# Stacking keys in two steps, one mask table, and reworked slots and second feed-forward in a four-layer gated cross-attention kernel

**Profile.** One profiled execution on the slowest core, in us unless ns is written; L12 is line 12 of the kernel. 1 busy time (PEld: TensorE's weight loads), 2 busy tenths in 40 slices (PEclk: granted clock), 3 DMA queues, 4 the chain that ended last, 5 costly groups with the idle time before them and its releaser, 6 DMA issues.

```text
span 340.7 us, 5728 instructions; the slowest of 8 cores (335.9 to 340.7 us)
## 1 busy us (share of the span) xinstructions
PE 291.3 (86%) x2194; PEld 177.2 (52%) x2194; DVE 216.9 (64%) x506; ACT 178.2 (52%) x366; POOL 115.1 (34%) x90
## 2 busy tenths in 40 slices
PE   0737879999988779988979889999989999888897
PEld 0524446666554435555634435444455557644696
DVE  5637895547236587699746554899989930335562
ACT  1550135666655404554654536999969951133372
POOL 6659265114892645223028389000000000010110
PEclk9985899999999987999997879999999999999999
DMA  6497599303000000000000000000000000592000
GB/s 152 130 218 136 126 313 311 96 28 104 3 2 0 19 2 0 2 2 2 4 2 0 0 0 2 0 0 1 1 2 0 0 2 0 168 325 89 0 4 6
DMA packets 10795, 19.17 MB, mean 56 GB/s; under 512 B 3079, under 2 KB 9523, under 8 KB 10256
## 3 DMA queue, kind: packets, MB, share of 16 engines
q1 hardware_dynamic: 10382, 17.62, 18.6%
q10 hardware_dynamic: 386, 1.19, 1.3%
HBM read 14.17 MB, written 0.05 MB: 42 GB/s over the span
## 4 chain that ended last, share of the span: by engine, by line
PE 52%; DVE 21%; ACT 10%; DMA 5%; POOL 5%; issue 4%; SPq 1%; ACTq 0%; DVEq 0%; POOLq 0%
PE psum L388 50%; DVE tops L1456 6%; ACT arena L1167 6%; DMA arena<-arena 2%; DMA M<-in_mask_rows 2%; DVE xn L1410 2%; POOL rk L1305 2%; POOL row_stat L1246 1%; DVE queries L1486 1%; POOL added L1295 1%; SPq L1950 1%; DMA pack_tokens<-in_tokens 1%; DVE mask_words L1451 1%; DVE stats L1517 1%; DVE stats L1399 1%
## 5 line engine op out<-in xcount | busy, mean ns | idle before, releaser
L1000 ACT ACTIVATE arena<-psum 121x800 f32<-121x800 f32 x40 | 33.5, 839 | 54.8 <-PE psum L388 54.7
L1246 POOL TENSOR_TENSOR row_stat<-row_stat,exponents 100x1 f32<-100x1 f32 x9 | 4.9, 546 | 129.9 <-DVE row_stat L1406 129.9
L388 PE MATMUL psum<-arena,queries 96*100 96x361 bf16 (+1 forms) x144 | 35.8, 349 | 10.6 <-DMA arena<-arena 6.5
L1451 DVE CUSTOM_DVE_ANT_0 mask_words<-psum,mask_words 100x722 bf16<-100x722 f32 x32 | 28.3, 908 | 18.8 <-PE psum L388 18.5
L388 PE MATMUL psum<-qeff,xkT 128*121 128x400 f32 (+2 forms) x104 | 36.7, 505 | 1.5 <-ACT arena L1167 1.1
L1167 ACT ACTIVATE arena<-psum,kbias,rk 121x100 f32<-121x100 f32 (+2 forms) x104 | 35.2, 446 | 4.8 <-PE psum L388 2.5
L388 PE MATMUL psum<-arena 121*9 121x100 f32 (+4 forms) x888 | 37.4, 252 | 0.0
L1305 POOL TENSOR_TENSOR rk<-n,exponents 121x16 f32<-121x16 f32 x12 | 35.1, 2929 | 1.0
L388 PE MATMUL psum<-arena,ctxn 121*128 121x400 f32 (+1 forms) x96 | 32.7, 500 | 0.0
L388 PE MATMUL psum<-queries,arena 104*121 104x200 bf16 (+3 forms) x200 | 30.8, 258 | 1.9 <-DVE queries L1486 1.4
L388 PEld LDWEIGHTS psum<-arena 121*9 121x9 f32 (+4 forms) x888 | 25.7, 97 | 12.7 <-issue 7.9
(11 more groups left out here) (382 smaller groups left out, 464.9 us busy)
## 6 DMA issues: line engine op xcount, KB each, us to landing
arena<-arena SPq DMA_DIRECT2D x24, 180.5 KB, 4.5
arena<-in_expert_W SPq DMA_DIRECT2D x2, 2048.0 KB, 14.4
pack_layer<-in_layer SPq DMA_DIRECT2D x1, 2757.0 KB, 19.0
pack_layer<-in_layer SPq DMA_DIRECT2D x1, 1810.5 KB, 11.2
ctxT<-in_ctxT SPq DMA_DIRECT2D x2, 361.0 KB, 5.5
pack_layer<-in_layer SPq DMA_DIRECT2D x1, 696.5 KB, 21.2
ctxn<-in_ctx SPq DMA_DIRECT2D x1, 665.5 KB
arena<-in_ctx SPq DMA_DIRECT2D x1, 665.5 KB
```

Of the source, the lines that this page charges most:

```text
L388: return pe.matmul(o, l, r, start=start, stop=stop, skip_group_check=True)
L1000: taken(act.activation(P3[0:CK, d % PROBS, :, :], slot(s, CK, GW), ACT.Exp))
L1246: pool.tensor_tensor(row_stat[0:T, 1:2], row_stat[0:T, 0:1], exponents[0:T, 0, 0:1], ALU.pow).then_inc(sem("deviation_inverted"), 1)
L1451: last = dve.tensor_tensor_reduce(masked[:, n % 2, :, :], slot(s, T, KQ), mask_rows[:, k0:k0 + 2 * KQ].rearrange("p (a k) -> p a k", a=2), ...
```

**Starting point.**

| what | from the profile |
|---|---|
| measured time | 340.4 us |
| the profiled execution | 342.49 us, span of its slowest core 340.7 us |
| TensorE, VectorE, ScalarE, GpSimd busy | 86%, 64%, 52%, 34% of the span |
| chain that ended last | TensorE 52%, VectorE 21%, ScalarE 10%, DMA 5%, GpSimd 5% |
| first attention, to the end of its heads | from 9.0 to about 101.9 us |
| second attention | from about 111 to 175 us |
| slots, latents up to their scores | 175 to 210 us |
| layer-2 scores, exponentials, values | 210 to 296 us |
| second feed-forward, layer 3, experts | 296 to 341 us |

**Computes.**

```python
# x: 100 tokens x 128; ctx: 1444 rows x 128; each line is one gated residual step
x = x + tanh(g_xattn[0]) * attention_16_heads_masked(layernorm(x), ctx)        # layer 0, head size 8
x = x + tanh(g_ffn[0])   * top_half_of_tokens(gelu_mlp)(layernorm(x))
x = x + tanh(g_xattn[1]) * [(1-gate) * self_attention + gate * cross_attention](layernorm(x), ctx)   # layer 1
x = x + tanh(g_ffn[1])   * slot_router(layernorm(x))     # 64 slots, top 8, softmax, one GRU step, wv, wo
x = x + tanh(g_xattn[2]) * perceiver(ctx, layernorm(x))  # layer 2: 16 heads of 64, rms-normed q and k,
                                                         # keys are layernorm(ctx) and the latents
x = x + tanh(g_ffn[2])   * ternary_mlp(layernorm(x))     # gelu, then layernorm over 512, then W_proj
x = x + tanh(g_xattn[3]) * one_head_attention(layernorm(x), own token + ctx)   # layer 3
x = x + tanh(g_ffn[3])   * experts_top2(layernorm(x))    # 8 experts
```

**Patch.** The key stacks of layer 0 are copied in two steps, the four head pairs of the first two groups first; for that the key weights and bias are permuted on the chip. The key-first mask table (a load, a GpSimd conversion) goes; the exponentials add the mask by a product of the row-first table with an identity. The load of layer 1 is split. GpSimd fills only the counting columns, and the rows of ones in pieces. Context statistics move to later steps. Three chunks' norms (of 6, 7, 8) go between the maxima of group 0 in the second attention, where there were two chunks' norms among the exponentials; three chunks instead of four are left for the slots. In the slots, wv and wo are multiplied beforehand, the exponential's argument is formed before the top 8 are marked, and GpSimd's folds wait for certain VectorE results. The latents' scale and bias move into the copy of their transpose. In the second feed-forward the layer norm's mean is taken out of the projection's weights and its inverse deviation multiplies the result. The last value half is handled by quarters; the own products of layer 3 move to GpSimd.

```diff
-    later = {("exp", 0, 0): ("context_stats", 0), ("exp", 0, 2): ("context_stats", 1), ("exp", 3, 1): ("key_mask",),
+    later = {("exp", 0, 3): ("context_stats", 0), ("exp", 0, 5): ("context_stats", 1), ("exp", 3, 1): ("key_mask",),
...
+        later = {("max", 0, 0, 0): ("slot_weights", 0), ("max", 0, 2, 0): ("slot_weights", 1),
+                 ("exp", 3, 0): ("ternary",), ("heads", 3): ("norm", NORMS_SLOTS[0], 0)}
...
+    [("max", 0, 1, 0), ("max", 0, 3, 0), ("max", 0, 1, 1), ("max", 0, 2, 1), ("max", 0, 3, 1), ("own_max", 0)]]
+SUM_PLACES = (("exp", 0, 4), ("exp", 1, 1), ("exp", 1, 4))
+NORMS0, NORMS_FFN, NORMS1, NORMS_SLOTS = range(0, 4), range(4, 6), range(6, 9), range(9, NCH)
...
-                    mm(o, identb[0:r, 0:r], bc(mask_keys[0:r, c, :], [r, GH, T], 1), stop=False)
+                    mm(o, mask_rows[:, key0:key0 + r], bc(identb[0:T, 0:T], [T, GH, T], 1), stop=False)
...
+                    elif kind == "slot_weights" and step[1] == 0:
+                        pe.wait_ge(sem("layer2_loaded"), 16)
+                        s = ring.fill(pe, step, "act")
+                        pe.transpose(bank(s, D, D), W["f1wv"], ident)
+                        for k, row in enumerate((W["lnlg"], W["lnlb"])):
+                            mm(bank(s + 1, D, D + 2)[:, D + k:D + k + 1], row[0:1, :], ones[0:1, 0:1])
+                        mm(bank(s + 1, 1, D), W["f1bv"], W["f1wo"]).then_inc(ring.full, 1)
+                    elif kind == "slot_weights":
+                        ring.after_emptied(pe, ("slot_weights", 0))
+                        s = ring.fill(pe, step, "act")
+                        mm(bank(s, D, D), slot_weights[:, :], W["f1wo"]).then_inc(ring.full, 1)
...
+                keep_clock(1 if layer else 3)
...
+            pe.wait_ge(sem("pair_halves_placed"), 1)
+            pe.wait_ge(sem("accumulators_set"), 1)
+            mm(bank(7, D, 1), pairs_halved, W["bk0"]).then_inc(sem("key_bias_drawn"), 1)
...
+            pe.wait_ge(sem("ternary_ready"), 1)
+            s = ring.fill(pe, ("proj_sums",), "dve")
+            for f in range(4):
+                m = mm(bank(s, 128, D), ones[:, :], scaled_proj[:, f, :], start=f == 0, stop=f == 3)
+            m.then_inc(ring.full, 1)
             norm(NORMS_SLOTS[0], 1)
-            norm(NORMS_SLOTS[1], 0)
             turn_tokens(3)
             ring.after_emptied(pe, ("turned", 3))
             s = ring.fill(pe, ("s_hidden",), "act")
             ring.after_emptied(pe, ("s_hidden",))
             s = ring.fill(pe, ("s_logits",), "dve")
             mm(bank(s, T, NSLOT), s_hidden, W["f1w2"]).then_inc(ring.full, 1)
...
+            norm(NORMS_SLOTS[1], 0)
             norm(NORMS_SLOTS[1], 1)
-            norm(NORMS_SLOTS[2], 0)
-            keep_clock(4)
+            keep_clock(1)
             pe.wait_ge(sem("alpha_ready"), 1)
             s = ring.fill(pe, ("s_inputs",), "dve")
             mm(bank(s, D, NSLOT), xn[:, :], s_chosen)
             mm(bank(s + 1, D, NSLOT), ones[0:T, :], s_chosen).then_inc(ring.full, 1)
             s = ring.fill(pe, ("s_turned",), "act")
             pe.transpose(bank(s, NSLOT, T), s_chosen, ident[0:T, 0:T]).then_inc(ring.full, 1)
-            keep_clock(4)
+            pe.wait_ge(sem("ternary_ready"), 1)
+            s = ring.fill(pe, ("later_bias",), "act")
+            for f in range(4):
+                m = mm(bank(s, 1, D), W["f2lnb"][:, f:f + 1], W["f2proj"][:, f * D:(f + 1) * D],
+                       start=f == 0, stop=f == 3)
+            m.then_inc(ring.full, 1)
...
-            norm(NORMS_SLOTS[2], 1)
             pe.wait_ge(sem("basis_ready"), 1)
-            s = ring.fill(pe, ("basis",), "act")
+            s = ring.fill(pe, ("basis",), "dve")
             for i in range(2):
                 m = mm(bank(s + i, D, BANK), basis[:, :], W["v2"][:, i * BANK:(i + 1) * BANK])
             m.then_inc(ring.full, 1)
+            ring.after_emptied(pe, ("slot_weights", 1))
+            s = ring.fill(pe, ("s_outputs",), "act")
+            mm(bank(s, NSLOT, D), ones[0:1, 0:NSLOT], slot_bias[:, :], stop=False)
             pe.wait_ge(sem("slots_stepped"), 1)
-            s = ring.fill(pe, ("s_values",), "act")
-            mm(bank(s, D, NSLOT), W["f1wv"], s_state).then_inc(ring.full, 1)
-            ring.after_emptied(pe, ("s_values",))
-            s = ring.fill(pe, ("s_outputs",), "act")
-            mm(bank(s, NSLOT, D), s_new, W["f1wo"]).then_inc(ring.full, 1)
+            mm(bank(s, NSLOT, D), s_state, slot_weights[:, :], start=False).then_inc(ring.full, 1)
             s = ring.fill(pe, ("s_out",), "dve")
             mm(bank(s, T, D), ones[0:1, 0:T], W["f1bo"], stop=False)
             ring.after_emptied(pe, ("s_outputs",))
             mm(bank(s, T, D), s_alphaT, s_outputs, start=False).then_inc(ring.full, 1)
-            norm(NORMS_SLOTS[3], 0)
-            pe.wait_ge(sem("ternary_ready"), 1)
-            s = ring.fill(pe, ("later_weights",), "act")
-            for f in range(4):
-                m = mm(bank(s, 1, D), W["f2lnb"][:, f:f + 1], W["f2proj"][:, f * D:(f + 1) * D],
-                       start=f == 0, stop=f == 3)
-            pe.wait_ge(sem("layer3_loaded"), 16)
-            mm(bank(s + 1, D, D + 1)[:, 0:D], W["q3T"], W["k3T"])
-            mm(bank(s + 1, D, D + 1)[:, D:D + 1], W["k3T"], W["bq3"]).then_inc(ring.full, 1)
+            norm(NORMS_SLOTS[2], 0)
+            norm(NORMS_SLOTS[2], 1)
...
+            for quarter in range(2):
+                if quarter == 0:
+                    pe.wait_ge(sem("third_quarter_shared"), 1)
+                else:
+                    ring2.after_emptied(pe, ("values2", 1))
+                for t in (4 + 2 * quarter, 5 + 2 * quarter):
+                    m = pe.transpose(bank(4 + quarter, D, 2 * T)[:, t % 2 * T:(t % 2 + 1) * T],
+                                     values2[:, t * D:(t + 1) * D], ident[0:T, 0:T])
+                m.then_inc(sem("late_quarters_turned"), 1)
+                if quarter == 0:
+                    s = ring2.fill(pe, ("out2",), "dve")
+                    mm(bank(s, T, D), ones[0:1, 0:T], W["bo2"], stop=False)
+                    ring2.after_emptied(pe, ("values2T", 0))
+                    for t in range(4):
+                        mm(bank(s, T, D), values2T[:, t, :], W["out2"][:, t * D:(t + 1) * D], start=False, stop=False)
...
-            keep_clock(8)
+            keep_clock(4)
...
-            keep_clock(10)
-            pe.wait_ge(sem("hidden2_normalised"), 1)
-            s = ring.fill(pe, ("hidden2T",), "act")
+            s = ring.fill(pe, ("bias2",), "dve")
+            mm(bank(s, T, D), ones[0:1, 0:T], bias_row2[:, :]).then_inc(ring.full, 1)
+            for half in range(2):
+                ring.after_emptied(pe, ("hidden2", half))
+                s = ring.fill(pe, ("hidden2T", half), "act")
+                for f in (2 * half, 2 * half + 1):
+                    m = pe.transpose(bank(s, 128, 2 * T)[:, f % 2 * T:(f % 2 + 1) * T], hidden2[:, f * 128:(f + 1) * 128],
+                                     ident[0:T, 0:T])
+                m.then_inc(ring.full, 1)
+            s = ring.fill(pe, ("ffn2",), "dve")
             for f in range(4):
-                m = pe.transpose(bank(s, 128, BANK)[:, f * T:(f + 1) * T], hidden2[:, f * 128:(f + 1) * 128], ident[0:T, 0:T])
-            m.then_inc(ring.full, 1)
-            s = ring.fill(pe, ("ffn2",), "dve")
-            mm(bank(s, T, D), ones[0:1, 0:T], bias_row2[:, :], stop=False)
-            ring.after_emptied(pe, ("hidden2T",))
-            for f in range(4):
-                m = mm(bank(s, T, D), hidden2T[:, f, :], scaled_proj[:, f, :], start=False, stop=f == 3)
+                if f % 2 == 0:
+                    ring.after_emptied(pe, ("hidden2T", f // 2))
+                m = mm(bank(s, T, D), hidden2T[:, f, :], scaled_proj[:, f, :], start=f == 0, stop=f == 3)
...
+            act.copy(pairs_halved.rearrange(halves, a=2, b=4), by_pair_half(ident))
+            act.copy(keys0_weights[:, :].rearrange(halves, a=2, b=4), by_pair_half(W["k0"])
+                     ).then_inc(sem("pair_halves_placed"), 1)
...
-            act.dma_start(mask_keys_in[0:CK, :, :], A["mask_keys"]).then_inc(sem("mask_keys_loaded"), 16)
...
-            taken(act.copy(xkT[:, S2:S2 + T], bank(s, D, T)))
+            taken(act.activation(xkT[:, S2:S2 + T], bank(s, D, T), ACT.Identity, scale=latent_affine[:, 0:1],
+                                 bias=latent_affine[:, 1:2]))
...
-                taken(act.activation(hidden2[:, half * F0 // 2:(half + 1) * F0 // 2], bank(s, T, F0 // 2), ACT.Gelu))
+                taken(act.activation(hidden2[:, half * F0 // 2:(half + 1) * F0 // 2], bank(s, T, F0 // 2), ACT.Gelu,
+                                     scale=row_stat[0:T, 1:2]))
...
-            pool.memset(Vo.rearrange("p s c h d -> p (s c h d)"), 1.0)
-            pool.memset(own_Vo.rearrange("p h d -> p (h d)"), 1.0).then_inc(sem("value_ones_set"), 1)
```

(129 more changed lines are left out.)

151 lines of the change are left out of this document (90 added, 61 removed).

**Forecast.** No single engine was taken to bound the kernel (TensorE busy 86%); time goes stage by stage. 340.4 - 6 - 2 - 5 - 3.5 - 1 - 1.2 = 321.7, with new waits 323 us, range 317 to 331.

**Outcome.** The edit saved 4.6% of the run time.

The kernel took 324.76 us (median, 323.57 to 326.31) where the kernel before took 340.34 us: a ratio of 0.9541, 95% interval 0.9497 to 0.9585. The forecast was 323 us, 317 to 331.

What follows compares the result with a forecast made beforehand.

Steps and rivals of the forecast that it cites:

- the start: Before the first exponentials: smaller GpSimd fill about 2.5 us back, second mask dropped, copies halved, new work 0.6; 6 us off.
- the second table: Start: the second mask is dropped with its load and conversion, which held VectorE until 17.6 us; no separate time given.
- The context statistics: First attention: statistics move behind the maxima of group 1, 1.18 us and their like; 2 us off.
- Norms between the maxima: Second attention: six norm products of about 0.86 us lengthen the maxima 3 to 4 us, about what leaves elsewhere; counted 0.
- Slots and latents: Normalisations without GpSimd beside them, sooner exponential, one product and copy less, latents' scale and bias folded; 5 of 6 us.
- Second feed-forward: Statistics to addition falls from 4.9 to about 2 us, and the first inverse leaves the chain; 3.5 us off.
- Last attention: Its own products, moved off VectorE, give 1.2 us.
- Value quarters: Handling the last value half by quarters gives 1 us.
- new waits: Whole kernel: some of the summed gain will meet new waits, so 323 us instead of 321.7.
- The feared way to slower: TensorE stays at lower clock from maxima to latents, mask's landing still sets the start: 343 us; slower given 0.03.

**Why the prediction was nearly right.**

**The main cause is the start, and it was undersized.** The forecast took 6 us off for the start; the first exponentials begin 7.45 us sooner (35.47 to 28.02 us, median of the cores), nearly half of the 16.35 us by which the median span shrank. The runs put sizes to its pieces. With the keys stacked at once again the first exponentials came 3.2 us later (3.7 forecast); with GpSimd's full fill again 2.0 us later (2.5 forecast; VectorE's token normalisation took 3.12 us beside it, 0.80 beside the short one); with both and the second mask table 8.0 us later, at 36.01 us, where the kernel before stood. The mis-sized term is the second table: it was said to be dropped, and no time was counted for it, yet about 2.8 us remain for it (8.0 less 3.2 and 2.0): with it the first stacks let TensorE begin 7.2 us behind their last part, 4.3 where only the stacking was put back. The table was not put back alone.

The forecast also read the start from the slowest core of the kernel before, the only one on which VectorE waited for the mask to land (0.81 us). On the seven others VectorE's own work came last there, and the forecast overlooked a second fill in it: GpSimd's 4.91 us over the rows of ones, beside which a cast took 2.93 us that takes 0.21 now. VectorE began on the keys about 1.0 us later for it. No run put this fill back, so its share of the 7.45 us stays open.

**The context statistics: 2 us forecast, nothing gained.** The step that failed is to count an operation of the chain of waits as time that its removal gives back. From the first exponentials to the first residual addition it took 63.98 us before and 63.89 after; the statistics still delay the last two maxima of group 1 (34.23 us in the chain). On cores where TensorE's granted clock stayed at 1.00 it was 63.9 us before and 63.65 after, so about 0.3 us was gained at most; five of the eight cores had 0.95 to 0.97 there after the change and took 64.3 to 66.1 us. What the forecast missed is their second role: with the start faster, the context rows, issued at about 24 us behind the key stacks, land later than the old places need them. With the statistics put back there, VectorE waited 4.8 to 6.4 us for the rows, and the stretch took 71.26 us. The move kept the gain of the start rather than adding to it.

**Norms between the maxima: 0 forecast, 0.5 us lost.** The maxima grew by 3.8 us and the rest of that attention shrank by 3.3, as the forecast had it (3 to 4 us, given back). With the three chunks' norms among the exponentials instead, the stretch from the end of the first feed-forward to the layer-2 scores took 94.75 us against 95.71: on the median core the products only change places. For the slowest core this is not settled, as the ratios of the times to the kernel before (0.9625, and 0.9541 with the norms between the maxima) have overlapping intervals.

**Slots and latents: 5 us forecast, 5.8 gained** (3.4 + 2.4). The single instructions go as forecast. Timeline of the normalisation in the slots, before and after, slowest cores:

```profile
177.02 1.27 DVE L1410 TENSOR_SCALAR xn<-pack_tokens,moments,row_stat 100x128 f32<-100x128 f32 x1 [0.66 <-POOL row_stat L1246]
```

```profile
166.47 0.35 DVE L1485 TENSOR_SCALAR xn<-pack_tokens,moments,row_stat 100x128 f32<-100x128 f32 x1 [0.67 <-POOL row_stat L1311]
```

Beside GpSimd's fold it took 1.27 us and now takes 0.35, in the slots and again for the latents; the product that ends the routing weights took 1.29 and takes 0.25; the products of 0.83 and 0.29 us that scaled and shifted the latents are gone. But the waits that the change puts on GpSimd's folds are not what clears them: without these waits the normalisation stayed at 0.35 us and the stretch at 28.3 us (29.0 with them). The 5.8 us also hold two things that the forecast did not count here: one chunk's norm products left these stages, and TensorE's granted clock rose. Before, it was 0.81 to 0.90 on every core; after, 1.00 on four cores in the slots (12.8 us, 13.7 to 14.5 on the others at 0.88) and on six in the latents (14.5 us, 15.7 on the others at 0.89). At nearly the same clock (0.90 and 0.88 or 0.89) the slots fell by 2.5 to 3.3 us and the latents by 2.1. How the gain splits among the merged product, the earlier exponential, the new order and these two was not tried.

**Second feed-forward: 3.5 forecast, 2.8 gained** (8.78 to 5.94 us, slowest cores). Start of the Gelu, before and after:

```profile
299.40 0.82 ACT L1195 ACTIVATE arena<-psum 100x256 f32<-100x256 f32 x2 [0.77 <-PE psum L388]
```

```profile
282.98 0.85 ACT L1258 ACTIVATE arena<-psum,row_stat 100x256 f32<-100x256 f32 x2 [0.82 <-PE psum L404]
```

Statistics to addition fell from 4.86 to 2.05 us, as forecast, and the Gelu begins 0.76 us sooner behind the addition (2.74 for 3.50). The overlooked step is the bias: its addition stands on VectorE ahead of the statistics, so that these begin 1.15 us behind the start of the Gelu (284.13 - 282.98) instead of 0.42 (299.82 - 299.40), and 0.73 us go back.

**Last attention: 1.2 forecast, 0.3 gained.** Timeline of its maxima after the change, slowest core:

```profile
290.60 0.46 POOL L1430 TENSOR_TENSOR arena<-arena 100x128 f32<-100x128 f32 x1 [2.73 <-DVE arena L1942]
291.02 0.41 POOL L1431 TENSOR_TENSOR arena<-arena,pack_layer 100x128 f32<-100x128 f32 x1
291.42 0.91 DVE L1947 TENSOR_REDUCE arena<-psum 100x1 f32<-100x722 f32 x1 [0.69 <-PE psum L404]
...
292.24 0.41 DVE L1950 TENSOR_REDUCE arena<-arena 100x2 f32<-100x256 f32 x1
...
292.57 0.91 DVE L1947 TENSOR_REDUCE arena<-psum 100x1 f32<-100x722 f32 x1
```

The step that failed is to take the whole of VectorE's own products, 1.3 us, as gained. Once they were gone the maxima waited 0.69 us for TensorE's scores (they begin 3.11 us behind the turning of the tokens, 3.74 before), and the one reduction that stays went between the two maxima, where it moves the second by 0.33 us.

**Value quarters: 1 forecast, 0.5 gained** over the whole of layer 2 (85.77 to 85.25 us).

The sum forecast, 18.7 us, was cut to 17.4 for new waits. The median spans fell by 16.35 us, the measured time by 15.6: 324.76 us against 323. That the total came so near is in part luck: the start and the slots were undersized by 2.3 us together, while the statistics, the maxima, the two late stages and the quarters were oversized by about 4.5. The feared way to slower, a lower clock from the maxima to the latents, did not come: the maxima had 1.00 on every core, and the stages behind them 1.00 on four to six of the eight.

**What to carry to other kernels.**

A start that is one serial chain (tokens, mask, splits, copies, first product) returns most of what is taken from any piece (2.0 us for a normalisation shorter by 2.3), and a load that merely shares the DMA engines with a piece of it seems to count too: count the bytes in flight beside the transfer that is waited for. When a stage is made to begin sooner, look through everything that had slack by its old time, loads above all: here one early wait for the context rows would have given back all that the start had gained by the first addition, and 5.8 us at the end of the kernel. An operation of the chain of waits is worth what the next limit behind it leaves, not its duration.

**What the runs showed of the hardware that was not expected.**

Where TensorE's granted clock is the lower one differs by the core, and it shifts with the work. In the kernel before, the slowest core had 0.73 from 125.40 to 137.80 us, behind maxima in which TensorE was busy 8.41 of 11.70 us. With norms filling the maxima the rest of that attention had 1.00 on six of the eight cores, and the slots 0.88 on four. With the norms back among the exponentials the rest had 0.93 to 0.97 on four cores, and the slots 1.00 on seven. The sum of the four stretches differed by 0.1 us between the slowest cores of the two runs and by 1.0 us in the median.

A 0.35 us operation of VectorE took 3.12 us in the kernel before and in both runs with the full fill, where GpSimd's fill began 0.1 us ahead of it, and ended 0.2 us behind the fill. A 0.21 us cast, begun 2.05 us into a second fill of the kernel before, took 2.93 us and ended 0.07 us behind that one. A 0.32 us operation that read PSUM, begun under the same fill at 10.56 us, kept its duration.
